# Receptance of a channel mixing as two products with scaled weights, in place of a mixed input

## The diff under test

The receptance no longer takes a mixed input. It becomes two products into one bank, the turned tile with `wrT` scaled by mu_r and the shifted tile with `wrT` scaled by 1 - mu_r. GpSimd makes the two scaled weights once. ScalarE's scaling and VectorE's mix are gone, and TensorE and ScalarE take up the tiles in another order.

```diff
             def setup_mixing():
                 pool.wait_ge(pool_setup, 1)
-                pool.tensor_scalar(mix[0][:, :], sp_("wkT"), sp_("mu_k"), None, ALU.mult)
-                pool.tensor_scalar(mix[1][:, :], sp_("wkT"), one_minus[:, 0:1], None, ALU.mult)
+                pool.tensor_scalar(mix_k[0][:, :], sp_("wkT"), sp_("mu_k"), None, ALU.mult)
+                pool.tensor_scalar(mix_k[1][:, :], sp_("wkT"), one_minus[:, 0:1], None, ALU.mult)
+                pool.tensor_scalar(mix_r[0][:, :], sp_("wrT"), sp_("mu_r"), None, ALU.mult)
+                pool.tensor_scalar(mix_r[1][:, :], sp_("wrT"), one_minus[:, 1:2], None, ALU.mult)
...
             def channel_mixing(o):     # ScalarE
 
                 for t in range(TILES):
-                    act.wait_ge(r_xT, TILES * o + t + 1)
-                    act.activation(tile(r_mu, t), xT_pad[:, t * P + 1:(t + 1) * P + 1], ACT.Copy, scale=sp_("mu_r"))\
-                        .then_inc(r_mu_made, 1)
-                for t in range(TILES):
                     act.wait_ge(r_k_mm, TILES * o + t + 1)
                     act.activation(tile(r_relu, t), r_k[t][:, 0:P], ACT.Relu).then_inc(r_relu_made, 1)
-                for t in range(TILES):
                     act.wait_ge(r_r_mm, TILES * o + t + 1)
                     act.activation(tile(r_gate, t), r_r[t][:, 0:P], ACT.Tanh, scale=0.5).then_inc(r_gate_made, 1)
...
                 for t in range(TILES):     # VectorE
-                    dve.wait_ge(r_mu_made, TILES * o + t + 1)
-                    dve.scalar_tensor_tensor(tile(r_mixed, t), xT_pad[:, t * P:(t + 1) * P], one_minus[:, 1:2],
-                                             tile(r_mu, t), ALU.mult, ALU.add).then_inc(r_mixed_made, 1)
-                for t in range(TILES):
                     dve.wait_ge(r_relu_made, TILES * o + t + 1)
...
                 def receptance(t):         # TensorE
-                    pe.wait_ge(r_mixed_made, TILES * o + t + 1)
-                    pe.matmul(r_r[t][:, 0:P], tile(r_mixed, t), sp_("wrT"), start=True, stop=True).then_inc(r_r_mm, 1)
+                    pe.matmul(r_r[t][:, 0:P], xT_pad[:, t * P + 1:(t + 1) * P + 1], mix_r[0][:, :], start=True, stop=False)
+                    pe.matmul(r_r[t][:, 0:P], xT_pad[:, t * P:(t + 1) * P], mix_r[1][:, :], start=False,
+                              stop=True).then_inc(r_r_mm, 1)
...
                 key(0)
+                receptance(0)
                 key(1)
-                receptance(0)
+                value(0)
                 receptance(1)
-                value(0)
                 value(1)
```

More of the change, by code:

```diff
@@ L183, in macaron_kernel @@
             sb(n, [P, TOK]) for n in ("a_dA", "a_Bx", "a_dB", "a_cg", "a_skip", "a_h", "a_hC"))
-        mix = [sb(f"mix_k{n}", [P, P]) for n in range(2)]
+        mix_k, mix_r = ([sb(f"mix_{m}{n}", [P, P]) for n in range(2)] for m in "kr")
         one_minus = sb("one_minus", [P, 2])
@@ L189, in macaron_kernel @@
         r_relu, r_sq, r_gate, r_t = (h_of(0, i) for i in range(IT))
-        r_mu, r_mixed = h_of(2, 0), h_of(2, 1)
         ones, nhalf = sb("ones", [P, P]), sb("nhalf", [P, S])
@@ L258, in macaron_kernel @@
         a_Dx, a_skip_made, a_hC_made, a_out_mm = sem("a_Dx"), sem("a_skip_made"), sem("a_hC_made"), sem("a_out_mm")
-        r_mu_made, r_mixed_made = sem("r_mu_made"), sem("r_mixed_made")
         r_xT, r_k_mm, r_r_mm, r_relu_made, r_sq_made, r_gate_made, r_v_mm, r_sum = (
@@ L1205, in key @@
                     for n in range(2):
-                        last = pe.matmul(r_k[t][:, 0:P], mix[n][:, :], xT_pad[:, t * P + 1 - n:(t + 1) * P + 1 - n],
+                        last = pe.matmul(r_k[t][:, 0:P], mix_k[n][:, :], xT_pad[:, t * P + 1 - n:(t + 1) * P + 1 - n],
                                          start=n == 0, stop=n == 1)
```

## What the kernel has to compute

```python
def channel_mixing(x):                      # x = layernorm(residual)
    x_prev = concatenate([zeros(B, 1, C), x[:, :-1, :]], axis=1)
    xr = mu_r * x + (1.0 - mu_r) * x_prev
    xk = mu_k * x + (1.0 - mu_k) * x_prev
    r = sigmoid(xr @ W_r.T)
    k_act = square(relu(xk @ W_k.T))
    return r * (k_act @ W_v.T)              # residual += 0.5 * this
```

## Baseline

| | before |
|---|---|
| time, median of 3 runs | 102.02 us (101.84 to 102.10) |
| time of the profiled execution | 101.97 us |
| its span, slowest core | 100.2 us |
| spans of the eight cores | 99.4 to 100.2 us |
| granted TensorE clock, mean of a core | 0.995 to 1.000 |
| busy TensorE, VectorE, ScalarE, GpSimd | 93.0, 73.8, 65.3, 7.5 us |
| first mixing, first key weights to last gated sum | 82.93 to 86.37 us |
| second mixing, the same | 95.05 to 98.23 us |

### One profiled run, no edit

One profiled execution on the slowest core, in us unless ns is written; L12 is line 12 of the kernel. 1 busy time (PEld: TensorE's weight loads), 2 busy tenths in 40 slices (PEclk: granted clock), 3 DMA queues, 4 the chain that ended last, 5 costly groups with the idle time before them and its releaser, 6 DMA issues.

```text
span 100.2 us, 1969 instructions; the slowest of 8 cores (99.4 to 100.2 us)
## 1 busy us (share of the span) xinstructions
PE 93.0 (93%) x693; PEld 87.0 (87%) x693; DVE 73.8 (74%) x260; ACT 65.3 (65%) x142; POOL 7.5 (7%) x19
## 2 busy tenths in 40 slices
PE   5999999999999999999989999999999979878680
PEld 5997999999899998879978999999999958757470
DVE  5455767855498699867874995777999886883872
ACT  5156959645845681777447977877777658957760
POOL 1000000018000000038500000000000000000000
PEclk9999999999999999999999999999999999999998
DMA  2999999992000000000000000091000000000001
GB/s 62 152 263 309 314 319 331 339 335 92 0 3 7 0 0 0 0 0 7 0 0 0 0 3 7 13 292 65 0 0 0 7 0 0 0 0 0 0 3 52
DMA packets 2473, 7.45 MB, mean 74 GB/s; under 512 B 280, under 2 KB 800, under 8 KB 2336
## 3 DMA queue, kind: packets, MB, share of 16 engines
q1 hardware_dynamic: 2464, 7.33, 24.4%
HBM read 7.19 MB, written 0.14 MB: 73 GB/s over the span
## 4 chain that ended last, share of the span: by engine, by line
PE 84%; DVE 8%; ACT 3%; issue 2%; DVEq 0%
PE y L1041 15%; PE z L976 8%; PE z L978 8%; PE z L977 8%; PE y L963 5%; PE y L968 4%; PE z L984 4%; PE y L976 2%; PE y L977 2%; PE y L978 2%; DVE xh L538 2%; PE y L1136 2%; PE z L1071 1%; PE SA L999 1%; PE z L1206 1%
## 5 line engine op out<-in xcount | busy, mean ns | idle before, releaser
L400 ACT ACTIVATE hidden<-z,early_params 128x256 f32<-128x256 f32 x72 | 29.9, 471 | 14.3 <-PE z L978 13.4
L976 PE MATMUL z<-xT_hi,w_hi 128*128 128x256 f32 x64 | 19.1, 298 | 0.0
L978 PE MATMUL z<-xT_hi,w_lo 128*128 128x256 f32 x64 | 18.0, 281 | 0.0
L977 PE MATMUL z<-xT_lo,w_hi 128*128 128x256 f32 x64 | 18.0, 281 | 0.0
L1041 PE MATMUL y<-w_raw,hidden 128*128 128x128 f32 x136 | 16.6, 276 | 0.0
L1041 PEld LDWEIGHTS y<-w_raw,hidden 128*128 128x128 f32 x136 | 15.9, 192 | 0.2
L976 PEld LDWEIGHTS z<-xT_hi,w_hi 128*128 128x128 f32 x64 | 12.1, 189 | 0.2 <-issue 0.2
L977 PEld LDWEIGHTS z<-xT_lo,w_hi 128*128 128x128 f32 x64 | 12.1, 189 | 0.1
L978 PEld LDWEIGHTS z<-xT_hi,w_lo 128*128 128x128 f32 x64 | 12.1, 188 | 0.0
L715 DVE TENSOR_TENSOR h_lo<-hidden,h_hi 128x512 fp32r<-128x512 f32 x14 | 9.7, 690 | 2.0 <-ACT h_hi L428 1.8
L963 PE MATMUL y<-w_hi 128*128 128x256 f32 x54 | 7.8, 292 | 0.0
(11 more groups left out here) (244 smaller groups left out, 189.9 us busy)
## 6 DMA issues: line engine op xcount, KB each, us to landing
w_raw<-w SPq DMA_DIRECT2D x8, 512.0 KB, 10.7
side_params<-side SPq DMA_DIRECT2D x1, 1221.0 KB, 15.7
w_raw<-w SPq DMA_DIRECT2D x2, 256.0 KB, 5.2
w_bc<-w_rows SPq DMA_DIRECT2D x1, 512.0 KB, 4.4
w_bc<-w_rows SPq DMA_DIRECT2D x1, 384.0 KB, 5.0
early_params<-early SPq DMA_DIRECT2D x1, 171.0 KB, 2.5
x_res<-x SPq DMA_DIRECT2D x1, 128.0 KB, 2.8
out<-x_res SPq DMA_DIRECT2D x2, 64.0 KB, 1.5
```

What stands on the lines that cost most here:

```text
L400: last = act.activation(h_of(q, i + n2), z[j % Z_BANKS][:, n2 * TOK:(n2 + 1) * TOK], ACT.Silu, bias=bias1(q, i + n2))
L976: pe.matmul(dst, hi, m_hi, start=start, stop=False)
L977: pe.matmul(dst, hi, m_lo, start=False, stop=False)
L978: return pe.matmul(dst, lo, m_hi, start=False, stop=stop)
```

## A guess before measuring

The prediction took each channel-mixing pass as bound by a chain across three engines. Delays of 0.35 us (first pass) and 0.3 us (second) summed to 0.65 us, so 102.02 became 102.67; it predicted 102.65 us, 102.2 to 102.95.

## Measured

The kernel now needs 0.74% more time.

| | before | changed |
|---|---|---|
| time, median of 5 runs each | 101.84 us (101.75 to 102.10) | 102.58 us (102.50 to 102.79) |
| ratio, 95% interval | | 1.0074 (1.0061 to 1.0088) |
| time of the profiled execution | 101.97 us | 102.52 us |
| its span, slowest core | 100.2 us | 100.7 us |
| busy TensorE, VectorE, ScalarE | 93.0, 73.8, 65.3 us | 93.7, 73.7, 64.1 us |

The change makes the kernel 0.74 us slower. The 80 us before the mixings scatter from core to core: the first mixing starts at 82.14 to 82.93 us on the eight cores before, and at 81.97 to 82.74 in the changed kernel. So the two traces are compared by distances that start at the first key weight load of a mixing. These agree on all eight cores of a kernel to 0.02 us.

A forecast was written before the change was run, and what follows sets the result against it.

The forecast's parts named there:

- First mixing, forecast 0.35 us: First pass: receptance 1 ends some 0.4 us later, so tanh, table load, root and everything behind move by about 0.35 us.
- The term that was too small: First pass: receptance 1 as load 18 after 82.93, 2.0 us plus about 0.25 us drain, so it ends at 85.2.
- Second mixing, forecast 0.3 us: Second pass: key 1 ends 0.45 us later, value 1 follows 1.17 us after, gating of tile 1 starts 0.3 us later.
- The passes cancel: Both passes: receptance loads fill TensorE's waits, earlier relu and square advance the first; 102.0 us; within 0.3% had chance 0.15.
- The relief of ScalarE and VectorE: First pass: taking mu_r scalings off ScalarE and mixes off VectorE does not reach the pass's end; no size given.
- The sum: Whole kernel: 0.35 us of the first pass plus 0.3 of the second, 0.65 us, so 102.02 becomes 102.67 us.

## Afterwards

### Why the prediction was right, and what it had too small

The main cause: the second product of each receptance adds two weight loads and 0.22 us to TensorE's stream, the new order puts them ahead of the two things that set the end, and what the removed work gives back is less than that: some 0.27 us of TensorE's wait for the mixed input in the first mixing, nothing in the second. With both products but the old order on TensorE and ScalarE the kernel was 0.50 us over before, so the new order adds 0.23 of the 0.73 us. The kernel was forecast at 102.65 us (102.2 to 102.95) and took 102.58 us. In the first mixing of the changed kernel the end is set by ScalarE's table load behind the tanh of tile 1, in the second by the chain from key 1 over relu 1, square 1 and value 1 to the gating of tile 1.

- **First mixing, forecast 0.35 us, measured 0.40.** The step was that receptance 1 becomes load 18 of TensorE's stream and ends 0.4 us later, and that tanh, a 1.28 us table load and the square root pass this on. It ended 0.45 us later (2.35 us after the first key load, from 1.90). The root started 0.40 us later, since before it had started 0.06 us behind the load, when VectorE's moments came (86.46), and now 0.01 us behind it. With the tanh of tile 1 left out, the load started at 1.94 us instead of 2.68 and the mixing took 0.13 us more than before instead of 0.40. The table load is the carrier of 0.26 of the 0.40 us: shown. The other 0.13 us are a delay of VectorE's moments, which lay hidden under the load and which the forecast did not name.
- **The term that was too small.** The 18 loads were counted as if they ran without a gap (2.0 us, and 0.25 for the last product). They did not: square 0 ended 1.35 us after the first key load and value 0's loads started at 1.41, where the stream alone would have been there at about 1.34 (0.89 for key 1's start, 0.45 for its four loads). Of the 0.1 us by which 2.35 exceeds 2.25, this gap is 0.07. So value 0 hangs on the square and not on its place in the stream: with one product for each receptance TensorE was through with key 1's loads at about 1.12, and value 0 still started at 1.41.
- **Second mixing, forecast 0.3 us, measured 0.33.** The step was that key 1 comes 0.45 us later and that relu 1, square 1 and value 1 follow it at the old distance, 1.17 us. Key 1 started at 0.89 us and not 0.44, and from its end to value 1's end took 98.05 - 96.87 = 1.18 us. Of the 0.45 us, 0.13 were absorbed, since before VectorE was busy with tile 0 when value 1 ended. With key 1 moved ahead of receptance 0, and nothing taken out, the second mixing cost 0.12 us over before instead of 0.33, and the first kept its 0.40. So each mixing has a carrier of its own: shown.
- **"The passes cancel" as the way to no loss.** The forecast named as the strongest way to no loss that the new loads fall into gaps in which TensorE waited for the mix or the square, and that an earlier relu and square pull the first mixing forward. The gap was there in the first mixing, but it was too small. With both products in the old order the kernel was 0.50 us over before: only 0.15 in the first mixing, where the gap took up some 0.27 of the 0.44 us of added loads, and 0.35 in the second, where value 0 then stood behind sixteen loads. With one product for each receptance, in the new order, it was still 0.28 us over before.
- **The relief of ScalarE and VectorE.** The forecast said that it does not reach the end of the first mixing. That does not hold. In the kernel before, TensorE waited there for the mixed input:

```profile
83.64 0.64 DVE L882 SCALAR_TENSOR_TENSOR hidden<-xT_pad,one_minus,hidden 128x128 f32<-128x128 f32 x2 [0.31 <-ACT hidden L463]
...
84.04 0.30 PEld L1212 LDWEIGHTS z<-side_params,hidden 128*128 128x128 f32 x2
...
84.34 0.30 PEld L1212 LDWEIGHTS SA<-side_params,hidden 128*128 128x128 f32 x2
...
86.29 0.17 DVE L529 BATCH_NORM_AGGREGATE mv<-stat 128x2 f32<-128x6 f32 x1
```

Receptance 1's loads start 0.06 us behind the end of the two mixes (84.28). Receptance 0's start 1.11 us after the first key load, and 0.90 where the products need no mix. With both products in the old order receptance 1 ended only 0.17 us later than before, though four more loads of 0.11 us stand ahead of that end: 0.27 us came back. So the 0.45 us of the changed kernel are 0.44 for the added loads, less 0.27, and 0.21 for value 0, which now stands ahead, and 0.07 for its wait for the square. The forecast's time for receptance 1 came out near all the same, because it counted the new stream from the first key load and so left the old wait out without saying so.

The time that the work took on its engines is a second part. Relu 0 started at 0.75 us, from 0.88, and square 0 at 1.06, from 1.27. With the removed work put back at a lower granted clock (0.81), its result unread, value 0 and everything behind it kept their places. At full clock value 0 follows square 0 by 0.06 us, so this part may keep it from slipping by another 0.19 us (an estimate: 1.27 + 0.27 + 0.06 = 1.60, from 1.41); no trace measured this, and it stays open. In the second mixing both starts are those of before (0.75; 1.07 and 1.06).

- **The sum.** 0.35 + 0.3 = 0.65 us forecast, 0.74 measured by time and 0.73 by distances in the trace.

The Trainium skill, page "ScalarE: Activation LUTs", section "What ACT_TABLE_LOAD costs", gives a table load as about 1283 ns and adds about 1380 ns of drain for each switch. The first agrees with the 1.28 us here. The second does not show: in the changed kernel the tanh ended at 85.40, the load ran from 85.42 to 86.70, and the root started at 86.71, so the measurement decides, and the price of the switch in this chain is 1.28 us.

### What to carry to other kernels

Before work is moved from two engines to a third, find for each stretch the one chain that sets its end and ask whether the removed work is in it, and how much of it. Here it was in the chain of the first mixing for some 0.27 us and in that of the second for nothing, and the products that replaced it went ahead of both chains. Where an engine must load a table or change over after its last piece of work in a stage, the time of that piece sets the next stage, even if its result is needed much later: with the tanh of tile 1 gone the next root came 0.26 us earlier. And on an engine that runs in order, count its stream in slots: an added fp32 product of 128 x 128 was 0.22 us for everything behind it up to the next wait for another engine, so what has the longest tail goes first, and that can be another product in each stage.

### What the runs showed of the hardware

In the experiments the granted clock of TensorE went to 0.81 of full speed on some or all cores, between its two levels of 1.2 and 2.4 GHz, after the first 10 to 20 us, in which TensorE had been busy almost throughout, and it stayed there through the mixings. The windows of core 2 with both products in the old order, with busy time and count of each engine, then the granted clock, the DMA share and GB/s:

```profile
0.00:10.00 10.00, 8.70 (x44) 7.84 (x45) 5.41 (x38) 4.74 (x10) 0.33 (x5) 1.00 0.78 196
10.00:20.00 10.00, 10.00 (x79) 9.78 (x78) 7.48 (x25) 7.42 (x20) 0.00 (x0) 0.91 0.98 327
20.00:60.00 40.00, 39.44 (x275) 37.65 (x275) 26.69 (x83) 21.29 (x45) 8.39 (x16) 0.81 0.08 28
```

Cores of one die, which holds cores 0 to 3, differed in it. In that execution the spans and mean granted clocks were:

```profile
core 0: 100.8 us, clock 0.997
core 1: 100.4 us, clock 1.000
core 2: 110.5 us, clock 0.839
core 3: 111.0 us, clock 0.839
```

The Trainium skill, page "TensorE: Matmul & The Clock Gate", section "Seeing it yourself", tells of a peak-current limiter that takes a whole die to 13/16 of the clock. The level agrees (0.81); that it takes the whole die does not hold here, where cores 0 and 1 kept the full clock beside 2 and 3. At the lower clock the distance from key 0's first load to key 1's, four loads, was 0.51 to 0.53 us instead of 0.44 to 0.46 (kernels with key 1 ahead of receptance 0), and the table load took 1.28 us as before.
